# Two waits ahead of the last but one group's scatters, and all pads sent by SyncE

## The edit

GpSimd waits for the last group's logits before the first scatter of the last but one group, and for the last group's ranks before the third. SyncE sends all eight pads, with one register load for each four row numbers; ScalarE sends none.

```diff
-PADS_SP = 5
+PADS = 4
+HELD = G - 2
...
-        def send_pads(eng, experts):
-
-            for e in experts:
-                row = eng.value_load(pad_row[0:1, e:e + 1], min_val=0, max_val=E * CAP - P)
-                eng.dma_start(dispatched[bass.ds(row, P), :], pads[:]).then_inc(pad_sent, 16)
...
-                send_pads(sp, range(0, PADS_SP))
+                for half in range(E // PADS):
+                    regs = row_regs[half]
+                    sp.reg_load(regs, pad_row[0:1, half * PADS:(half + 1) * PADS])
+                    for row in [sp.snap(reg, min_val=0, max_val=E * CAP - P) for reg in regs]:
+                        sp.dma_start(dispatched[bass.ds(row, P), :], pads[:]).then_inc(pad_sent, 16)
...
                 pool.wait_ge(slotted, f * G + k + 1)
+                if k == HELD:
+                    pool.wait_ge(logits, f * G + k + 2)
                 for i in range(k * TPG, (k + 1) * TPG):
+                    if k == HELD and i == k * TPG + TPG // 2:
+                        pool.wait_ge(ranked, f * G + k + 2)
                     nc.gpsimd.indirect_dma_start(
...
-                if k == G - 1:
-                    act.wait_ge(pads_at, f + 1)
-                    send_pads(act, range(PADS_SP, E))
```

## What the kernel has to compute

```python
def ffn(x_):                                   # 4096 x 128, after a layer norm
    logits = x_ @ router.T
    idx = argmax(logits, axis=-1)              # one expert of 8 for each token
    h = silu(x_ @ gate[e].T) * (x_ @ up[e].T)  # e = idx of the token, 256 wide
    y = h @ down[e].T
    ys = (silu(x_ @ w_gate_s.T) * (x_ @ w_up_s.T)) @ w_down_s.T
    return y + ys

x = x + 0.5 * ffn(layernorm(x))
x = x + attention(layernorm(x))
x = x + 0.5 * ffn(layernorm(x))
```

## Baseline

| | |
|---|---|
| median of 3 runs | 306.7 us (305.62 to 307.37) |
| the profiled execution | 307.94 us, its span 306.2 us |
| granted TensorE clock, mean | 0.928 of full speed |
| busy: TensorE, VectorE, ScalarE, GpSimd | 264.1, 193.3, 161.3, 172.7 us |
| chain that ended last, by engine | TensorE 42%, GpSimd 23%, issue 11%, DMA 8%, VectorE 8%, ScalarE 3% |
| its largest lines | L972 (expert gate and up) 24%, L394 (the scatter) 16%, L982 (expert down) 11% |
| L394, 64 scatters | 63.7 us busy, 995 ns each |
| median landing | scatter 2.4 us, pads 2.1 us |

### Its profile

One profiled execution on the slowest core, in us unless ns is written; L12 is line 12 of the kernel. 1 busy time (PEld: TensorE's weight loads), 2 busy tenths in 40 slices (PEclk: granted clock), 3 DMA queues, 4 the chain that ended last, 5 costly groups with the idle time before them and its releaser, 6 DMA issues.

```text
span 306.2 us, 7644 instructions
## 1 busy us (share of the span) xinstructions
PE 264.1 (86%) x1804; PEld 215.5 (70%) x1804; DVE 193.3 (63%) x761; ACT 161.3 (53%) x375; POOL 172.7 (56%) x223
## 2 busy tenths in 40 slices
PE   8789999839999999885499988999689999999930
PEld 2457677519999999845366667866379999999520
DVE  4647656723566666527996999867616666766353
ACT  2635542324677776324498677741437777774100
POOL 6467787700665756733337788877204557667500
PEclk9899999966999999995776999999979999999995
DMA  7961111431332332118000011113322332331098
GB/s 196 340 255 52 39 48 63 124 72 34 81 93 73 94 81 64 52 55 220 0 4 19 27 39 35 46 44 96 91 57 69 82 82 80 89 83 44 17 283 267
DMA packets 35134, 27.51 MB, mean 90 GB/s; under 512 B 4983, under 2 KB 32125, under 8 KB 34848
## 3 DMA queue, kind: packets, MB, share of 16 engines
q1 hardware_dynamic: 25472, 16.12, 19.2%
q0 software_dynamic: 4544, 8.54, 8.4%
q10 hardware_dynamic: 5088, 2.50, 2.7%
HBM read 15.37 MB, written 12.68 MB: 92 GB/s over the span
## 4 chain that ended last, share of the span: by engine, by line
PE 42%; POOL 23%; issue 11%; DMA 8%; DVE 8%; SPq 3%; ACT 3%; POOLq 0%; DVEq 0%; ACTq 0%
PE bank L972 24%; POOL dispatched L394 16%; PE bank L982 11%; POOL scale_f L383 4%; DMA back<-returned 3%; PE bank L961 3%; DVE st_f L592 2%; DMA dispatched<-xn,slot 2%; SPq L352 2%; DMA returned<-ey,token 1%; SPq L325 1%; PE bank L897 1%; DMA xs<-dispatched 1%; ACT xn L465 1%; POOL returned L423 1%
## 5 line engine op out<-in xcount | busy, mean ns | idle before, releaser
L423 POOL DMA_INDIRECT returned<-ey,token x78 | 76.1, 976 | 67.3 <-DVE ey L816 47.3
L972 PE MATMUL bank<-xsT,wgu 128*128 128x128 f32 x624 | 86.1, 285 | 0.0
L972 PEld LDWEIGHTS bank<-xsT,wgu 128*128 128x128 f32 x624 | 79.7, 201 | 0.3 <-issue 0.2
L394 POOL DMA_INDIRECT dispatched<-xn,slot x64 | 63.7, 995 | 20.4 <-issue 18.6
L897 PE MATMUL bank<-xnT,gu 128*128 128x512 f32 x128 | 64.6, 632 | 3.7 <-DVE hs L640 2.8
L810 DVE TENSOR_TENSOR eh<-eg,bank 128x256 f32<-128x256 f32 x78 | 32.8, 421 | 37.9 <-ACT eg L540 28.0
L540 ACT ACTIVATE eg<-bank 128x256 f32<-128x256 f32 x78 | 30.0, 384 | 37.2 <-PE bank L972 36.6
L514 ACT ACTIVATE wgu<-gu 128x512 f32 x78 | 48.2, 623 | 0.6 <-issue 0.6
L982 PE MATMUL bank<-wdn,eh 128*128 128x128 f32 x312 | 47.4, 277 | 1.0 <-DVE ey L816 0.8
L489 ACT ACTIVATE sg<-bank 128x512 f32<-128x512 f32 x32 | 18.8, 590 | 49.3 <-PE bank L897 41.9
L982 PEld LDWEIGHTS bank<-wdn,eh 128*128 128x128 f32 x312 | 40.7, 192 | 2.1 <-DVE eh L810 1.1
(11 more groups left out here) (99 smaller groups left out, 281.9 us busy)
## 6 DMA issues: line engine op xcount, KB each, us to landing
xs<-dispatched SPq DMA_DIRECT2D x80, 66.0 KB
back<-returned SPq DMA_DIRECT2D x16, 256.0 KB, 5.2
gu<-in_gu SPq DMA_DIRECT2D x1, 2048.0 KB, 11.6
out<-xres ACTq DMA_DIRECT2D x8, 256.0 KB, 4.1
returned<-ey,token POOLq DMA_INDIRECT x78, 2.2
dn<-in_dn SPq DMA_DIRECT2D x1, 1024.0 KB, 12.7
dispatched<-xn,slot POOLq DMA_INDIRECT x64, 2.4
dispatched<-pads SPq DMA_DIRECT2D x11, 66.0 KB, 2.1
```

The lines of the kernel that those rows point to most:

```text
L394: nc.gpsimd.indirect_dma_start(dispatched[:, :], bass.IndirectOffsetOnAxis(slot[:, i:i + 1], 0), xn[:, i, :], None, bounds_check=last_row) ...
L423: nc.gpsimd.indirect_dma_start(returned[:, :], bass.IndirectOffsetOnAxis(token[:, s:s + 1], 0), ey[:, s, :], None, bounds_check=last_token ...
L972: last = nc.tensor.matmul(bank[4 + s % GR][:, i * P:(i + 1) * P], wgu[:, s % GR, i * P:(i + 1) * P], xsT[:, s // 2 % TURNS, s % 2, :], sta ...
```

## Expected

It took each FFN's dispatch to end in a chain of 32 GpSimd scatters, last landing, SyncE's block loads and TensorE-bound expert blocks. Hold +0.5 to +0.6 us, pads 0: 306.7 + 0.5 gives 307.2 us, range 305.7 to 308.6.

## Measured

Run time went up by 0.54%.

The change makes the kernel slower: 308.84 us (median of 28 runs, 306.99 to 310.44) against 307.11 us (28 runs, 305.22 to 308.98), a ratio of 1.0054 with a 95% interval of 1.0035 to 1.0073. That is 1.66 us, between 1.07 and 2.24 us.

The account below looks back on a forecast made before the run.

Parts of the forecast that it names:

- the size of the hold: Second FFN, first held scatter: waits about 0.5 us for logits, perhaps 0.1 us to restart; sum +0.5 to +0.6 us.
- The first FFN: First FFN's held scatters: logits and ranks are ready when GpSimd arrives, so both new waits are met: 0 us.
- The wait for the ranks: Second FFN, third held scatter: moved from 209.8 to 210.3, after the ranks (209.69), so the second wait is free.
- The pads: Second FFN: SyncE's eight pads land near 218, before the last scatter at 218.6, so they stay hidden: 0 us.
- nearly whole: End of each FFN's dispatch: a delay of GpSimd's last scatter reaches the end nearly whole, through block loads and expert blocks.
- a falling clock: Before second FFN's blocks: longer TensorE idle, clock to 1.2 GHz, another 1 us or so, 308.4 us; slower had 0.16.

## Afterwards

### Why the prediction was wrong

The prediction was 307.2 us, range 305.7 to 308.6, with 0.72 on no change beyond 0.5% and 0.16 on slower. Measured were 308.84 us, slower by 0.54%, above the range.

**The main cause.** In the second FFN GpSimd stands still before the first scatter of the last but one group (the first held scatter) until the last group's logits are there, and its scatters are on the path that sets the end. The scatter starts 1.23 us late, to within 0.01 us in all four traces that have this wait. The two waits put alone into the kernel before gave a ratio of 1.0075 (1.0044 to 1.0107); the changed kernel without them 0.9998 (0.9965 to 1.0030); with each wait one scatter later, where it is already met, 0.9984 (0.9953 to 1.0015).

**The step that failed: the size of the hold.** It said "a hold of about 0.5 us, and perhaps 0.1 us to start again". The first half was right: the logits ended 0.45 us after the scatter was due. The second half was a guess with no row behind it, and it is the larger term: from the end of the logits (205.07) to the start of the scatter (205.85) it took 0.78 us, 0.74 of them after the wait itself had ended. The sum should have been 1.2 us, and 307.9 as the likeliest time. That alone doesn't reach the measured time. The prediction started from 306.7 us, the median of 3 runs before the change, where 28 runs give 307.11; from there the hold gives 308.3, inside the stated range, and 0.5 us are left, on which more stands below.

Both prices of a blocked wait stood in the trace before the change. Each time it is the end of VectorE's work (start and length), then the scatter that waited for it. The first pair is the first scatter of results in the second FFN, the second the very first scatter of the dispatch:

```profile
231.29 0.28 DVE L816 COPY ey<-bank 128x128 f32<-128x128 f32 x1
```

```profile
232.35 0.96 POOL L423 DMA_INDIRECT returned<-ey,token  x1 [15.12 <-DVE ey L816]
```

```profile
12.93 0.19 DVE L682 TENSOR_REDUCE slot<-place 128x4 int32<-128x32 f32 x1
```

```profile
13.42 1.20 POOL L394 DMA_INDIRECT dispatched<-xn,slot  x1 [1.82 <-DVE slot L682]
```

A scatter of results has its waits in instructions of their own, as the kernel puts a no-op behind each: it started 0.78 us after the event (231.57 to 232.35). Of the ten scatters of results that stood blocked for over 1 us in that trace, nine started 0.76 to 0.78 us after the copy that they waited for, and one (at 249.68) 0.46. The scatter with a single wait, for its slots, started 0.30 us after the event (13.12 to 13.42).

The held scatter has two waits ahead of it, for the slots and for the logits, and the one for the logits ends in an instruction of its own. The wait for the ranks is the only one ahead of its scatter. When it alone was kept, it blocked as well, but the scatter started 0.27 us after the event and 0.16 us late, and the whole took 306.47 us against 307.13. That a wait in an instruction of its own makes the difference is what these rows agree on; no run changed only that. Where both waits were met, as in the first FFN, they cost nothing. The Trainium skill, page "Perfetto Trace Analysis", section "Identifying Dependency Chains", says that an instruction that waits on several engines may get extra semaphore instructions inserted ahead of it. The trace agrees: a piece of 0.02 us in GpSimd's queue stands on the line of the wait for the logits (L393), where there are two waits, and none where there is one.

**The first FFN.** That both new waits are met there when GpSimd arrives, at 0 us, was right: its first held scatter follows in the even step of 1.28 us.

**The wait for the ranks.** That the second wait, before the third held scatter, is free in the changed kernel was right. It is so because the first hold pushes the scatters back; without that hold it cost its scatter 0.16 us.

**The pads.** That all eight pads from SyncE stay hidden was right: eight pads from two loads took 4.58 us where five took 4.89, and the first block load still started 0.23 us after the last scatter had landed; the pads alone changed nothing (ratio 0.9998).

**The delay is carried to the end "nearly whole".** It was carried whole, and somewhat more may have come on top: the hold is 1.23 of 1.66 us, though the interval (1.07 to 2.24) holds 1.23 alone. Single traces show a place for more. From the start of the last scatter to the end of the blocks' first 24 gate and up matmuls it took 12.77 us before the change and 13.54 after; 13.61 to 13.81 in the three other traces with the hold; 12.80 with each wait one scatter later and 12.69 with the wait for the ranks alone. With the pads alone, which don't hold GpSimd, it took 14.58, so such a loss comes without the hold too.

TensorE's mean granted clock was 0.924 in the runs of the change and 0.930 in those of before. It was 0.92 or less in 16 of the 39 runs with the change or its waits alone, and in 1 of 78 without the wait for the logits. The prediction named a falling clock, at another 1 us or so, as the way to slower, by a longer idle stretch of TensorE before the second FFN's blocks. That stretch did grow, from 0.87 to 2.30 us; but when dummy matmuls of 1.67 us were put into it and 0.85 us were left, the clock behind it was 0.66 as with the change, the 24 matmuls took 5.08 us (5.35 with the change, 4.54 before), and the kernel took 310.42 us. So the lower clock goes with the blocking wait, and how it comes about, and what it adds to the 1.23 us, stay open.

### What to carry to other kernels

Before putting a new wait on an engine that runs back to back on the critical path, compare its event with the due start of the instruction behind it, and add the restart as the traces show it for that engine. Here it was 0.78 us after the event with the wait in an instruction of its own, more than the 0.45 us by which the event was late, and 0.27 us with a single wait. To be free the event must come that much ahead of the due start: the ranks came 0.11 us ahead of it and still cost 0.16 us. If the wait must be there, put it where it is already met: one scatter later it cost nothing. And look up the restart in the trace before, at a scatter that did stand idle and was released by another engine, rather than guess it.

### What was not expected of the hardware

- The restart of GpSimd's indirect DMA after a blocking wait had two sizes: 0.78 us after the event where the wait for the logits ended in an instruction of its own, 0.27 us where the wait for the ranks was the only one. In the trace before the change they are 0.76 to 0.78 us (nine scatters of results) and 0.30 us (the first scatter).
- A second trace of the same program showed the same 1.23 us of hold with a total 3.4 us longer (311.06 against 307.62 us), at a mean clock of 0.908 against 0.929: a difference of the size sought is found by the step between two instructions, not by the spans of two profiled executions.
